# Kernel scales stored in 64-byte runs, the bias quantised later, and the kernel chunks shifted by two tiles

## The edit

The transposed kernel reaches the chip in another layout: partition p holds the columns 16p to 16p+15 of the kernel, where it held the columns p, 128+p, and so on. The 16 scales of a partition are then neighbours in DRAM, one run of 64 bytes, where each was an element of 4 bytes by itself. VectorE's quantisation of the bias row moves from between the evictions of V's group 0 (tokens 2176 on) to those of group 1. Kernel chunk k is loaded and quantised in the tiles 3k+2 to 3k+4, where it was 3k to 3k+2.

```diff
 # sync_program, attention
         for t in range(NT):
             h, qt = t // 4, t % 4
-            if t % 3 == 0 and t < 48:
-                if t >= 3:
-                    e.wait_ge(kern_q, t // 3)
-                e.dma_start(kst[:], kern_d[:, t // 3 * 2048:(t // 3 + 1) * 2048]).then_inc(kern_ld, 16)
+            if t % 3 == 2 and t < 50:
+                k = t // 3
+                if k >= 1:
+                    e.wait_ge(kern_q, k)
+                e.dma_start(kst[:], kern_d[:, k * 2048:(k + 1) * 2048]).then_inc(kern_ld, 16)
 # gpsimd_program
         e.wait_ge(skale_ok, 1)
-        e.dma_start(sksh.rearrange("(c p) -> p c", p=128), skpT[:],
-                    allow_slow_non_contiguous=True).then_inc(skale_st, 16)
-        e.dma_start(skrh.rearrange("(c p) -> p c", p=128), skrT[:],
-                    allow_slow_non_contiguous=True).then_inc(skale_st, 16)
+        e.dma_start(sksh.rearrange("(p c) -> p c", p=128), skpT[:]).then_inc(skale_st, 16)
+        e.dma_start(skrh.rearrange("(p c) -> p c", p=128), skrT[:]).then_inc(skale_st, 16)
 # vector_program, V
         v.drain().then_inc(kmax_ok, 1)
-        evict_v(17, 0)
-
-        v.wait_ge(fb_ld, 16)
-        v.reduce_max(sm1[0:1, 0:1], fb_row, axis=AX, apply_absolute_value=True)
-        v.drain()
-        v.tensor_scalar(sm1[0:1, 1:2], sm1[0:1, 0:1], 1.0 / 127.0, 1e-30, OP.mult, OP.max)
-        v.drain()
-        v.reciprocal(sm1[0:1, 2:3], sm1[0:1, 1:2])
-        v.drain()
-        v.tensor_scalar(fb_row, fb_row, sm1[0:1, 2:3], None, OP.mult)
-        evict_v(18, 0)
-        v.drain()
-        v.tensor_scalar(fb_row, fb_row, ROUND, ROUND, OP.add, OP.subtract)
-        v.drain()
-        v.tensor_scalar(bq_row, fb_row, sm1[0:1, 1:2], None, OP.mult).then_inc(fbias_ok, 1)
-        for t in range(19, 32):
+        for t in range(17, 32):
             evict_v(t, 0)
         for t in range(32):
             evict_v(t, 1)
+            if t == 2:
+
+                v.wait_ge(fb_ld, 16)
+                v.reduce_max(sm1[0:1, 0:1], fb_row, axis=AX, apply_absolute_value=True)
...
+                v.tensor_scalar(fb_row, fb_row, sm1[0:1, 2:3], None, OP.mult)
+            if t == 4:
+                v.drain()
+                v.tensor_scalar(fb_row, fb_row, ROUND, ROUND, OP.add, OP.subtract)
+                v.drain()
+                v.tensor_scalar(bq_row, fb_row, sm1[0:1, 1:2], None, OP.mult).then_inc(fbias_ok, 1)
 # vector_program, attention
-                if m == 2 and t < 48:
-                    quant_kernel(t // 3, t % 3)
+                if m == 2 and 2 <= t < 50:
+                    quant_kernel((t - 2) // 3, (t - 2) % 3)
 # on the host
-    kt = np.ascontiguousarray(
-        kern.T.reshape(16, 128, 2048).transpose(1, 0, 2).reshape(128, 16 * 2048))
+    kt = np.ascontiguousarray(kern.T.reshape(128, 16 * 2048))
```

More of the change, by code:

```diff
@@ L786, in vector_program @@
             evict_v(t, 1)
+            if t == 2:
+                v.wait_ge(fb_ld, 16)
+                v.reduce_max(sm1[0:1, 0:1], fb_row, axis=AX, apply_absolute_value=True)
+                v.drain()
+                v.tensor_scalar(sm1[0:1, 1:2], sm1[0:1, 0:1], 1.0 / 127.0, 1e-30, OP.mult, OP.max)
+                v.drain()
+                v.reciprocal(sm1[0:1, 2:3], sm1[0:1, 1:2])
+                v.drain()
+                v.tensor_scalar(fb_row, fb_row, sm1[0:1, 2:3], None, OP.mult)
+            if t == 4:
+                v.drain()
+                v.tensor_scalar(fb_row, fb_row, ROUND, ROUND, OP.add, OP.subtract)
+                v.drain()
+                v.tensor_scalar(bq_row, fb_row, sm1[0:1, 1:2], None, OP.mult).then_inc(fbias_ok, 1)
             if t == 8:
```

## What the kernel has to compute

```python
# layer norm without gain; x is (4, 4096, 2048)
x = x + _layernorm(attn(_layernorm(x), Wqkv_w, Wqkv_b, out_w, out_b))
x = x + _layernorm(ffn(_layernorm(x), kernel, bias))

# attn: 16 heads of 128, softmax over 4096 keys, then the output projection
# ffn:
def fake_quant(x, bits, axes):
    qmax = 2.0 ** (bits - 1) - 1.0
    amax = jnp.max(jnp.abs(x), axis=axes, keepdims=True)
    scale = jnp.where(amax > 0, amax / qmax, jnp.ones_like(amax))
    return jnp.clip(jnp.round(x / scale), -qmax, qmax) * scale

bq = fake_quant(bias, 8, -1)
xq = fake_quant(x, 8, -1)
kq = fake_quant(kernel, 8, 0)          # one scale per column
y = relu(jnp.einsum('bsd,df->bsf', xq, kq) + bq)
y = fake_quant(y, 8, -1)
```

## Where the time went without the edit

| | us |
|---|---|
| median of 3 runs | 2922.55 (2921.51 to 3050.46) |
| the profiled execution's own time | 2929.48 |
| its span (core 7, the slowest) | 2927.5 |
| spans of cores 0 to 7 | 2910.8, 2890.6, 2911.7, 2923.7, 2920.2, 2896.8, 2909.9, 2927.5 |
| mean granted TensorE clock of core 7 | 0.983 of full speed |
| busy: TensorE matmuls | 2799.2 (96%) |
| busy: VectorE | 1659.3 (57%) |
| busy: ScalarE | 1350.1 (46%) |
| one kernel chunk (1 MB), issue to landing, median of 16 | 9.0 |
| TensorE, V projection, 1984 matmuls in sum | 435.0 |

### One profiled run, no edit

One profiled execution on the slowest core, in us unless ns is written; L12 is line 12 of the kernel. 1 busy time (PEld: TensorE's weight loads), 2 busy tenths in 40 slices (PEclk: granted clock), 3 DMA queues, 4 the chain that ended last, 5 costly groups with the idle time before them and its releaser, 6 DMA issues.

```text
span 2927.5 us, 41331 instructions; the slowest of 8 cores (2890.6 to 2927.5 us)
## 1 busy us (share of the span) xinstructions
PE 2799.2 (96%) x14589; PEld 1219.2 (42%) x14589; DVE 1659.3 (57%) x2243; ACT 1350.1 (46%) x1369; POOL 58.3 (2%) x106
## 2 busy tenths in 40 slices
PE   4999999999979999989999999999999988999996
PEld 2444444444434444434444444444444433444443
DVE  4545534444432111257777777777766654888887
ACT  4623300000000000078888888888888872444443
POOL 0100000000010000000000000000000000000000
PEclk9999999999989999999999999999999998999998
DMA  7565432323252212142333333332322373223231
GB/s 203 166 149 144 128 99 82 102 80 103 86 37 67 54 54 74 44 124 73 73 87 75 75 89 73 81 79 73 73 59 59 68 108 67 50 67 84 61 80 58
DMA packets 205255, 249.48 MB, mean 85 GB/s; under 512 B 119116, under 2 KB 174496, under 8 KB 192128
## 3 DMA queue, kind: packets, MB, share of 16 engines
q1 hardware_dynamic: 182744, 199.47, 24.7%
q0 software_dynamic: 17888, 44.74, 9.4%
q10 hardware_dynamic: 4424, 2.64, 0.3%
HBM read 221.88 MB, written 67.39 MB: 99 GB/s over the span
## 4 chain that ended last, share of the span: by engine, by line
PE 90%; DMA 5%; DVE 2%; ACT 1%; DVEq 1%; issue 1%; SPq 0%; ACTq 0%; POOLq 0%
PE psF L498 22%; PE psS L583 16%; PE psO L573 14%; PE psF L491 13%; PE psY L651 8%; PE psF L661 7%; PE psS L593 7%; DMA xst<-x 1%; DMA vhh<-vst 1%; DMA kst<-kern 1%; PE psT L482 1%; DMA rdB<-rdh 1%; PE psN L509 0%; DMA wvb<-x 0%; DMA rdh<-rdT 0%
## 5 line engine op out<-in xcount | busy, mean ns | idle before, releaser
L1036 ACT ACTIVATE P<-psS 128x1024 bf16<-128x1024 f32 x1024 | 992.3, 1021 | 473.6 <-PE psS L583 468.0
L498 PE MATMUL psF<-h1fm,wfc 128*128 128x512 bf16 x3072 | 674.2, 380 | 1.9 <-ACT h1fm L981 1.9
L841 DVE TENSOR_TENSOR acc<-acc,P 128x2048 bf16<-128x2048 bf16 x384 | 470.5, 1225 | 232.3 <-ACT P L1036 219.8
L583 PE MATMUL psS<-Qh,Kh 128*128 128x512 bf16 x2048 | 532.0, 382 | 0.0
L573 PE MATMUL psO<-P,Vh 128*128 128x512 bf16 x2048 | 526.6, 379 | 2.4 <-DVE rdT L820 1.5
L491 PE MATMUL psF<-wvb,h1fm 128*128 128x512 bf16 x1984 | 435.0, 382 | 16.8 <-DVE vst L703 16.6
L498 PEld LDWEIGHTS psF<-h1fm,wfc 128*128 128x128 bf16 x3072 | 297.5, 98 | 366.2 <-issue 16.5
L711 DVE TENSOR_SCALAR qk<-psF,bqkv_sb 128x512 bf16<-128x512 f32 x192 | 143.9, 751 | 366.0 <-PE psF L498 359.6
L573 PEld LDWEIGHTS psO<-P,Vh 128*128 128x128 bf16 x2048 | 200.4, 98 | 245.1 <-issue 4.4
L491 PEld LDWEIGHTS psF<-wvb,h1fm 128*128 128x128 bf16 x1984 | 194.5, 98 | 251.9 <-issue 23.9
L703 DVE TENSOR_TENSOR vst<-psF,bvB 128x512 bf16<-128x512 f32 x128 | 88.2, 691 | 350.0 <-PE psF L491 298.3
(11 more groups left out here) (117 smaller groups left out, 1411.1 us busy)
## 6 DMA issues: line engine op xcount, KB each, us to landing
xst<-x SPq DMA_DIRECT2D x24, 1024.0 KB, 8.9
wfc<-wqk POOLq DMA_DIRECT2D x32, 512.0 KB, 6.1
ktst<-kernT SPq DMA_DIRECT2D x16, 1024.0 KB, 7.5
khh<-qk SPq DMA_DIRECT2D x128, 128.0 KB, 1.8
kst<-kern SPq DMA_DIRECT2D x16, 1024.0 KB, 9.0
out<-zt SPq DMA_DIRECT2D x16, 1024.0 KB, 5.2
rdB<-rdh SPq DMA_DIRECT2D x63, 256.0 KB, 4.7
Kh<-khh SPq DMA_DIRECT2D x15, 1024.0 KB, 7.4
```

Of the source, the lines that this page charges most:

```text
L498: mm = e.matmul(psB[n % 4], wfc[fc % 2][:, dc * 128:(dc + 1) * 128], h1fm[:, dc * 4096 + tt * 512:dc * 4096 + (tt + 1) * 512], start=(dc = ...
L583: mm = e.matmul(psS[n % 3][:, j * 512:(j + 1) * 512], Kh[p][:, kc * 128:(kc + 1) * 128], Qh[p][:, qt * 512:(qt + 1) * 512], start=False, s ...
L841: v.tensor_add(acc[:], acc[:], P[m][:]).then_inc(acc_ok, 1)
L1036: s.activation(P[g // 2][:, g % 2 * 1024:(g % 2 + 1) * 1024], psS[n % 3][:], AF.Exp, scale=SMS).then_inc(p_exp, 1)
```

## A guess before measuring

The prediction took TensorE, busy 96% of the span, to bound the kernel. Its terms, 19.6 + 13.9 = 33.5 us, were cut to 30 us of 2922.55, giving 2892 us (2881 to 2908 in 8 cases of 10).

## On the chip

New time over old: 0.9925, so faster.

The changed kernel takes 2900.47 us in the median of six runs, the kernel before 2923.34 us; the ratio is 0.9925, with a 95% interval of 0.991 to 0.9939. That is 22.9 us less, and the forecast was 2892 us (2881 to 2908). The medians are over all executions; the ratio goes by the fast ones alone, in which no die's cores ran at a lower granted clock. The profiled execution took 2901.07 us, its spans by core are 2882.0 to 2899.1 us, and the slowest core is again core 7.

The account below looks back on a forecast made before the run.

Parts of the forecast that it names:

- First term, the stall in V: Start of V on the second 2048 tokens: 16.64 us TensorE wait plus 3 us slow restart; 19.6 us to go nearly whole.
- Second term, the first chunk: Attention's start: TensorE idles 10.86 us while VectorE awaits the first kernel chunk, plus about 3 us restart; 13.9 us gained.
- The strongest objection: In attention, all 16 chunks fall behind head and value loads, each stopping TensorE some 3 us; 48 us lost, about 2938 us.
- the allowance for what stays: Whole kernel: 33.5 us cut to 30 us, since other cores wait less and one, or a remaining wait, may set the end.

## Afterwards

### Why the prediction was right, and what it left out

**The main cause.** TensorE bounds this kernel, and it stood still at two places. Storing the scales as 4-byte elements held the stores of V, so that VectorE had no buffer to evict into and TensorE no free bank; putting these stores back alone made V 399.4 us long instead of 387.3. Loading the first kernel chunk at attention's start, among two broadcast rows, the next head's K and a slice of the output weights, held VectorE and through it TensorE (which of these loads held the chunk, no run separates); putting the chunks back alone made attention, up to the load of the output weights, 1096.0 us long instead of 1083.7. Moving the bias did nothing by itself: with the old place put back alone V stayed at 387.3 us. Whether it cost something beside the 4-byte stores is not shown: V was 402.3 us before and 399.4 with the stores alone put back.

**First term, the stall in V: right.** I expected 19.6 us on the slowest core, 16.64 us of waiting and 3 us of slow restart, to go nearly whole. That core's V stage went from 407.2 to 387.3 us, which is 19.9 us. I had left one or two microseconds to the small loads of the softmax bounds that follow; they cost nothing, since all eight cores show 387.3 us. The granted clock in the 40 us around the stall went from 0.81 to 1.00, that is, it stayed at 2.4 GHz; before, it stood at 0.50, the level of 1.2 GHz, from 860 to 876 us, after TensorE had stood idle since 855.

**Second term, the first chunk: right.** I expected 13.9 us, 10.86 of waiting and 3 of restart; the same core gained 14.0 us up to the load of the output weights (1097.8 to 1083.8). Both terms are prices of the slowest core of one execution. In the mean of the cores the two places gave 15.0 and 9.6 us (402.3 to 387.3, and 1093.3 to 1083.7), so the agreement of the two sums to half a microsecond holds for that core and is in part luck.

**The strongest objection: it did not happen.** I had named the chance that all 16 chunks now wait behind loads of heads and values. They do, a little. VectorE's idle time before the chunks on the slowest core, and the landing times (min, median, max), before and then in the changed kernel:

```profile
  DMA kst<-kern: 27.9, 7
...
DMA to landing us min/median/max: 7.9/9.0/21.2
```

```profile
  DMA kst<-kern: 39.7, 15
...
DMA to landing us min/median/max: 8.8/10.5/12.8
```

Fifteen chunks wait, 39.7 us in all, where before seven had waited 27.9 us. But none reaches TensorE, which waits for VectorE on no core between attention's start and the issue of the output weights' load (10.9 us on the slowest core before): the stretch of attention that holds them is 1083.4 to 1084.0 us on all eight cores, although on one core VectorE waits 3.0 us in sum for its chunks and on another 50.0. Before, one wait held 17.64 of the 27.9 us, and that one reached TensorE.

**The step that was mis-sized: the allowance for what stays.** The sum was 33.5 us, and the two places gave 33.9 us. I took off 3.5 us, because other cores wait less and one of them, or a wait that remains, might set the end. That core 7 would spend longer in a stretch that the change does not touch had no term at all. What came off at the end of attention was 10.7 us on the slowest core, and 8.5 us in the mean of the cores (85.6 to 94.1 us). There each core loads three slices of the output weights while the last tiles need small transfers for their inverse sums. That the length hangs on this burst is shown: with one of its three slices loaded earlier the stretch fell to 86.6 us and the median to 2893.34 us. That it needs the other cores is shown too: alone on the chip the changed kernel takes 82.0 us there and the kernel before 81.4, so on one core the two hardly differ in this stretch.

Why the changed kernel suffers more is not shown; the traces give a reading of it. The stalls had been unequal, and the cores came to the burst at times that lay up to 30.9 us apart; now it is 11.2. That spread alone does not order the kernels: with the bias put back it was 8.1 us, and the stretch 91.1; with the scale stores put back, 12.6 and 92.1. The distance within pairs of cores does better. Taking the cores as 0 and 1, 2 and 3, 4 and 5, 6 and 7, with the kernel before, the changed one and the three with one part put back, there are 20 pairs. The stretch (mean of the two) against the distance of their issues:

| distance of the two cores' issues | pairs | stretch, mean (range), us |
|---|---|---|
| under 5 us | 5 | 95.9 (91.9 to 98.6) |
| 5 to 10 us | 6 | 91.5 (90.6 to 93.0) |
| over 10 us | 9 | 85.9 (82.7 to 89.6) |

Of all 105 ways of pairing eight cores this one has the strongest correlation (-0.86, the next -0.80). The marks are times from each core's own first instruction, so the distances hold only as far as the cores start together, and no run set the distance of two cores on purpose. The Trainium skill, "HBM Reference", section "Specifications (TRN2)", says that the two cores of a memory domain share its bandwidth and that a DMA-bound change should be measured with both at work. The pairing agrees with that. That section of the Trainium skill gives some 358 GB/s per core with both streaming; here core 7 moved 97 GB/s in the mean of the stretch. That does not settle whether the limit was met: the mean takes in the quiet after the burst, and it counts the weights at the 2 bytes in which they land (the three slices are 6.3 MB of it), while DRAM holds them in 4. What the two cores contend for stays open.

**From the sum to the median.** The profiled spans fell by 28.4 us: 33.9 gained at the two places, 5.3 more because this core happened to reach V earlier, 10.7 given back, 0.1 lost in the output stage. The medians fell by 22.9 us. The remaining 5.5 us are the choice of the run: the profiled execution of before (2929.48) lay 6.1 us over its median, that of after (2901.07) 0.6 us.

### What to carry to other kernels

When one wait is repaired on all cores, look for the next place where they load together: here the end of attention, which the change does not touch, gave back a third of the gain (10.7 of 33.9 us on the slowest core), perhaps because the cores now come to it closer together. A small store in 4-byte elements is cheap in bytes (8 KB) and was dear here in what it held up with eight cores storing at once, so read it from the landing times of its neighbours; and give each large first load of a stage its turn after those that the stage needs at once. A price taken from the slowest core holds for that core, and the page's run may lie some microseconds beside the median.

### What was not expected of the hardware

The 4-byte stores stopped TensorE with eight cores making them, and not with one. On one core V takes 387.3 us with them or without; the first store lands after 8.5 us. With eight cores at work it landed after 22.1 us on the slowest, and V took 394.7 to 407.2 us. The Trainium skill, "DMA: Bandwidth & Descriptors", section "Rules for kernel authors", says that a strided last dimension becomes one descriptor per element and should be laid out contiguously. The trace agrees in that the store in 64-byte runs landed in 2.1 us on the slowest core of eight. On one core the change would have looked smaller: there it is worth 5.7 us (2880.57 to 2874.86, one execution of each), and the stretch with the first chunk accounts for 6.1.
